# A graph network kernel's opening: two load queues, products of zeros on TensorE, and another order of weight halves and statistics

**Trace summary.** How to read it: one execution, slowest core, us unless ns; L and a number is a source line. 1 busy time by engine, 2 the same in 40 slices (tenths; PEclk the granted TensorE clock), 3 DMA queues, 4 the chain that set the end, 5 groups by cost and what they waited for, 6 DMA issues and landing times.

```text
span 1748.0 us, 37398 instructions
## 1 busy us (share of the span) xinstructions
PE 1721.0 (98%) x11776; PEld 1709.8 (98%) x11776; DVE 1435.3 (82%) x3939; ACT 1023.0 (59%) x2158; POOL 734.9 (42%) x933
## 2 busy tenths in 40 slices
PE   7999999999999999999999999999999999999996
PEld 7999999999999999999999999999999999999996
DVE  6888888888888888888878888888888888888886
ACT  5565555556555655565655566656565655656564
POOL 4655566555656555668712221222212122211222
PEclk9999999999999999999999999999999999999998
DMA  5110111111111101121222101222011220212210
GB/s 203 44 59 30 60 48 60 42 32 58 51 57 53 49 30 60 51 97 43 72 64 64 61 29 45 66 63 66 24 50 61 66 63 24 66 45 66 63 42 19
DMA packets 82103, 98.16 MB, mean 56 GB/s; under 512 B 5152, under 2 KB 80416, under 8 KB 82080
## 3 DMA queue, kind: packets, MB, share of 16 engines
q1 hardware_dynamic: 82080, 97.87, 17.5%
HBM read 72.69 MB, written 25.17 MB: 56 GB/s over the span
## 4 chain that ended last, share of the span: by engine, by line
PE 96%; POOL 1%; ACT 1%; DVE 1%; issue 1%; DMA 1%; SPq 0%; ACTq 0%; DVEq 0%; POOLq 0%
PE n_ps_w L71 11%; PE n_ps_w L81 11%; PE n_ps_w L76 11%; PE n_ps_wh L71 8%; PE n_ps_wh L76 8%; PE n_ps_wh L1030 8%; PE n_ps_ctx L76 4%; PE n_ps_ctx L81 4%; PE n_ps_lin L76 4%; PE n_ps_lin L81 4%; PE n_ps_lin L71 4%; PE n_ps_ctx L71 4%; PE n_ps_u L1051 3%; PE n_ps_u L1052 3%; PE n_ps_u L357 3%; PE n_ps_u L1053 3%
## 5 line engine op out<-in xcount | busy, mean ns | idle before, releaser
L548 POOL TENSOR_TENSOR n_proj_lo<-n_proj,n_proj_hi 128x384 fp32r<-128x384 f32 x256 | 260.7, 1021 | 62.0 <-ACT n_proj_hi L471 61.8
L1215 POOL TENSOR_TENSOR n_c_sigma<-n_c_var,n_half 128x2 f32<-128x2 f32 x64 | 44.5, 695 | 566.3 <-DVE n_c_var L1317 566.3
L71 PE MATMUL n_ps_w<-n_w_hi,hT_halves 128*128 128x384 f32 x1152 | 271.6, 343 | 1.2 <-ACT n_ident_r L533 1.2
L81 PE MATMUL n_ps_w<-n_w_lo,hT_halves 128*128 128x384 f32 x1152 | 262.7, 335 | 0.0
L76 PE MATMUL n_ps_w<-n_w_hi,hT_halves 128*128 128x384 f32 x1152 | 262.6, 335 | 0.0
L471 ACT ACTIVATE n_proj_hi<-n_proj 128x384 fp32r<-128x384 f32 x256 | 133.0, 519 | 165.8 <-DVE n_proj L732 164.7
L732 DVE TENSOR_TENSOR n_proj<-n_ps_w,row 128x384 f32<-128x384 f32 x256 | 142.1, 555 | 83.4 <-PE n_ps_w L81 78.4
L76 PEld LDWEIGHTS n_ps_w<-n_w_hi,hT_halves 128*128 128x128 f32 x1152 | 206.1, 188 | 0.0
L81 PEld LDWEIGHTS n_ps_w<-n_w_lo,hT_halves 128*128 128x128 f32 x1152 | 206.0, 188 | 0.0
L71 PEld LDWEIGHTS n_ps_w<-n_w_hi,hT_halves 128*128 128x128 f32 x1152 | 194.9, 189 | 1.5 <-ACT n_ident_r L533 1.5
L1151 ACT ACTIVATE n_wh_hi<-n_ps_wh 128x512 fp32r<-128x512 f32 x192 | 113.4, 591 | 95.5 <-PE n_ps_wh L1030 95.2
(11 more groups left out here) (144 smaller groups left out, 4790.2 us busy)
## 6 DMA issues: line engine op xcount, KB each, us to landing
x_in<-x SPq DMA_DIRECT2D x64, 384.0 KB, 4.3
x_res<-x SPq DMA_DIRECT2D x64, 384.0 KB, 3.6
x<-x_out SPq DMA_DIRECT2D x32, 384.0 KB, 2.8
out<-x_out SPq DMA_DIRECT2D x32, 384.0 KB, 2.8
adj_in<-adj SPq DMA_DIRECT2D x64, 128.0 KB, 3.9
n_w_raw<-weights SPq DMA_DIRECT2D x9, 576.0 KB, 6.5
adjT<-adj_t SPq DMA_DIRECT2D x32, 128.0 KB, 2.5
row<-rows SPq DMA_DIRECT2D x12, 192.0 KB, 8.4
```

Source lines behind the costliest of these rows:

```text
L71: pe.matmul(out, a_hi, b_hi, start=(i == 0), stop=False)
L81: last = pe.matmul(out, a_hi, b_lo, start=False, stop=(i == len(pairs) - 1))
L548: pool.tensor_tensor(proj_lo[:, b, m], proj[:, b, m], proj_hi[:, b, m].bitcast(F32), ALU.subtract).then_inc(proj_lo_ready, 1)
```

**Old kernel.**

| what | value |
| --- | --- |
| device time, median of 3 | 1749.73 us (1749.31 to 1750.05) |
| the profiled execution: its own time, its span | 1749.79 us, 1748.0 us |
| TensorE busy | 1721.0 us, 98% of the span |
| x of the first group landed, VectorE's statistics begin | 3.86 us |
| relu that writes the high half of hT, ScalarE | at 9.57 us, 0.81 us |
| low half of hT, VectorE | at 10.94 us, 0.95 us |
| third weight's high half, ScalarE | at 13.43 us, 1.16 us |
| `ident_r`, ScalarE | at 14.50 us, 0.29 us |
| low half of a weight, VectorE | 1.36 us |
| scores, six products, on the chain at 29.78 us | 0.71 us |

**Task.**

```python
h = jnp.maximum(_layernorm(x, axis=-1), 0.0)
# per layer of the first block
u = jnp.einsum('bid,bjd->bij', h, h) / temper
a = jax.nn.softmax(u, axis=-1)
delta = a * adjacency_matrix
attn = delta / (jnp.sum(delta, axis=-1, keepdims=True) + 1e-10)
hl = h @ wl.T + b_l
hs = h @ ws.T + b_s
hr = h @ wr.T + b_r
ctx = jnp.einsum('bij,bjd->bid', attn * upper, hl) + diag_a[..., None] * hs + jnp.einsum('bij,bjd->bid', attn * lower, hr)
o = (ctx - mean) / jnp.sqrt(var + LN_EPS) * g + beta
h = jax.nn.relu(o)
```

**Patch.** The first loads are issued by SyncE and ScalarE, each on its own queue; `const` comes in two parts. GpSimd writes zeros to `ident_r`, and TensorE multiplies them 18 times ahead of the first transposes and 6 times behind them, before ScalarE writes the rounded identity there. ScalarE makes the high half of weight 0 ahead of the first normalisation, that of weight 2 behind the cross scores' copy, and that of weight 4 at the end of step 0. VectorE makes the low halves of weights 2 and 3 within step 0; the latter was GpSimd's.

```diff
--- before.py
+++ after.py
@@ -223,7 +223,7 @@
         adj_loaded = [sem(f"adj_loaded{s}") for s in range(STREAMS)]
         x1_stored = shared.x1_stored
         w_hi_ready, w_lo_ready = sem("w_hi_ready"), sem("w_lo_ready")
-        half_ready = sem("half_ready")
+        half_ready, zeros_ready, zeros_used = sem("half_ready"), sem("zeros_ready"), sem("zeros_used")
         o_ready, oT_psum, hT_ready = sem("o_ready"), sem("oT_psum"), sem("hT_ready")
         hT_hi_ready, hT_lo_ready = sem("hT_hi_ready"), sem("hT_lo_ready")
         u_cross_ready, mirror_psum, ident_r_ready = sem("u_cross_ready"), sem("mirror_psum"), sem("ident_r_ready")
@@ -276,12 +276,11 @@
                 return sp.dma_start(row[:, r, :], rows[r:r + 1, :].partition_broadcast(P))
 
             load_x(0, 0)
-            sp.dma_start(const[:], consts).then_inc(ident_loaded, 16)
-            for i in range(3):
-                load_weights(i)
-                load_row(i).then_inc(first_rows_loaded, 16)
+            load_weights(0)
+            load_x(0, 1)
+            load_weights(2)
             load_adj(0, 0)
-            load_x(0, 1)
+            sp.dma_start(const[:, C_UPPER:, :], consts[:, C_UPPER:, :]).then_inc(first_rows_loaded, 16)
             sp.dma_start(col[:], columns).then_inc(rows_loaded, 16)
             load_adj(0, 1)
             for i in range(3, 6):
@@ -415,8 +414,18 @@
                 if not last:
                     scores(it, k + 1)
 
+            def multiply_zeros(times):
+
+                zeros = ident_r[:].unsqueeze(1).to_broadcast([P, 4, S])
+                for _ in range(times):
+                    last = pe.matmul(ps_w[:, 0, :], ident_r[:], zeros, start=True, stop=True)
+                last.then_inc(zeros_used, 1)
+
+            pe.wait_ge(zeros_ready, 1)
+            multiply_zeros(18)
             pe.wait_ge(ident_loaded, 16)
             transpose_o(0, 0, first=True)
+            multiply_zeros(6)
             scores(0, 0)
             pe.wait_ge(ident_r_ready, 1)
             step(0, 0, first=True)
@@ -510,8 +519,6 @@
                     c_normalise(it, k - 1)
                 proj_high(it, k, 1, LEFT)
                 denominator(it, k)
-                if first:
-                    weights_high(4)
                 proj_high(it, k, 1, RIGHT)
                 act.wait_ge(aT_ready, after(it, k, 1, 1))
                 act.activation(aT_hi[:], aT[:], ACT.Copy).then_inc(aT_hi_ready, 1)
@@ -525,14 +532,20 @@
                 if not last:
                     copy_cross(it, k + 1)
 
+
+            act.dma_start(const[:, C_IDENT, :], consts[:, C_IDENT, :]).then_inc(ident_loaded, 16)
+            act.dma_start(raw[1], weights[1]).then_inc(w_loaded[1], 16)
+            for r in range(3):
+                act.dma_start(row[:, r, :], rows[r:r + 1, :].partition_broadcast(P)).then_inc(first_rows_loaded, 16)
+            weights_high(0)
             x_normalise(0, 0)
-            weights_high(0)
             relu_hT(0, 0)
             weights_high(1)
-            weights_high(2)
+            act.wait_ge(zeros_used, 2)
             act.activation(ident_r[:], ident, ACT.Copy).then_inc(ident_r_ready, 1)
             copy_cross(0, 0)
-            step(0, 0, first=True, split=(5,))
+            weights_high(2)
+            step(0, 0, first=True, split=(4, 5))
             act.wait_ge(rows_loaded, 16 * (1 + ROWS - 3))
             with act.Fori(0, iters - 2) as it:
                 for k in (1, 2, 3, 4):
@@ -597,14 +610,9 @@
                 proj_low(it, k, 0, RIGHT)
                 if k in (2, 3):
                     x_power(it, k)
-                if first:
-                    weights_low(3, (0,))
                 proj_low(it, k, 1, LEFT)
-                if first:
-                    weights_low(3, (1,))
                 proj_low(it, k, 1, RIGHT)
                 if first:
-                    weights_low(3, (2,))
                     weights_low(4)
                     weights_low(5, (0,))
                 if k in (3, 4):
@@ -614,6 +622,7 @@
                     weights_low(i)
                 c_power(it, k)
 
+            pool.memset(ident_r[:].bitcast(F32), 0.0).then_inc(zeros_ready, 1)
             pool.memset(minus_half[:], -0.5).then_inc(half_ready, 1)
             pool.wait_ge(half_ready, 1)
             x_power(0, 0)
@@ -744,9 +753,12 @@
                 dve.wait_ge(aT_hi_ready, after(it, k, 1, 1))
                 dve.tensor_tensor(aT_lo[:], aT[:], aT_hi[:].bitcast(F32), ALU.subtract).then_inc(aT_lo_ready, 1)
 
-            def step(it, k):
+            def step(it, k, first=False):
                 proj_bias(it, k, 0)
                 score_max(it, k)
+                if first:
+                    x_shift_of(0, 1)
+                    weights_low(2)
                 if k in (1, 2):
                     x_stats_of(it, k + 1, 0)
                 proj_bias(it, k, 1)
@@ -755,6 +767,8 @@
                 proj_bias(it, k, 3)
                 mask_attn(it, k)
                 attn_diagonal(it, k)
+                if first:
+                    weights_low(3)
                 if k in (2, 3):
                     x_shift_of(it, k)
                 attn_low(it, k)
@@ -794,14 +808,12 @@
             weights_low(0)
             hT_low(0, 0)
             weights_low(1)
-            weights_low(2)
             for b in range(G):
                 x_stats_of(0, 1, b)
             x_mean_of(0, 1)
             x_var_of(0, 1)
-            x_shift_of(0, 1)
-            dve.wait_ge(first_rows_loaded, 16 * 3)
-            step(0, 0)
+            dve.wait_ge(first_rows_loaded, 16 * (3 + 1))
+            step(0, 0, first=True)
             dve.wait_ge(rows_loaded, 16 * (1 + ROWS - 3))
             with dve.Fori(0, iters - 1) as it:
                 for k in (1, 2, 3, 4):
```

**Predicted.** TensorE was taken to set the time, with the gain limited to the opening, up to the context product. An earlier, faster first projection saves 3.5 us, 3.2 after give-back: 1749.7 - 3.2 = 1746.5 us, range 1745.2 to 1748.5.

**After the run.** Change in run time: -0.21%.

The changed kernel took 1746.31 us (median of 15 runs, 1745.85 to 1746.76), against 1750.08 us (1749.31 to 1750.62) for the kernel before on the same chips: a ratio of 0.9979, 95% interval 0.9972 to 0.9986, or 3.77 us less. The profiled execution took 1746.31 us, with a span of 1744.3 us. The forecast was 1746.5 us. The time lies next to it, but for reasons that are only partly those forecast.

A forecast was written before the change was run, and what follows sets the result against it.

The forecast's parts named there:

- the opening is settled at the context product: Opening: its end is the context product's wait for VectorE's low attention half, ending near 24.5 instead of 27.77 us.
- the first projection runs at full pace: First projection's three passes: with the zeros they run at the later pace instead of half pace, giving back 1.5 us.
- the first projection starts 2.0 us earlier: Opening: earlier weight 0, quick transposes and quick scores bring the first projection to about 12.8 us, 2.0 earlier.
- VectorE's added halves give back some 0.3 us: First step: VectorE's low halves of weights 2 and 3 give some back, leaving 3.2 us of 3.5.
- Everything behind it is unchanged work: All after the context product's wait in the opening: unchanged work, so the 3.2 us saved there is the whole gain.
- The way to the other side: Opening: weight 0 lands only at 8.4, TensorE cools before the transposes; the step ends 0.8 us later, at 1750.5 us.

**Why the prediction was right in its total, and wrong in two of its terms.**

The forecast was 1746.5 us (1745.2 to 1748.5), and 1746.31 us were measured. The 3.77 us have two main causes. 2.22 us come in the opening, and 2.06 of them are gone without the zeros (0.16 are left, which is within the scatter between the openings of two executions): the zeros bring TensorE to the full clock ahead of the first projection once the new order lets that projection follow the scores without a gap. Neither works alone: the zeros in the kernel before changed nothing (1749.71 us against 1749.72). The other 1.5 us come in the second block, from VectorE's program having become one instruction longer. The opening was forecast as 3.2 us, the second block as nothing; that the total came out next to the forecast is luck, as the two errors cancelled.

- **That the opening is settled at the context product, where TensorE waits for VectorE's low half of the attention,** held for the place and hardly for the wait. That product's second pass started at 25.55 us instead of 27.77, and from there to 843 us the lead stayed at 2.19 us. But only 0.41 us of wait stood there before, and 0.17 now. What settles the time is when TensorE starts its first projection and at which pace it works from there; in the kernel before with the zeros alone, and in the changed kernel without the second zeros, it waited there for nothing and was as late as 27.88 and 27.40 us.
- **That the first projection runs at full pace, worth 1.5 us,** held: 1.59 us instead of 3.05. Without any zeros the changed kernel's first projection took 18.13 - 15.25 = 2.88 us, the context product's second pass started at 27.61 us, and it took 1748.13 us, against 1749.72 for the kernel before beside it. The reason that I gave was too simple, though. The 18 zeros at the head do not carry the clock over the 3.4 us of idling behind them to the first projection: it fell to 0.50 near 11 us. It was back shortly after 14, with the six behind the transposes in place. Without those six it was back only at about 19 us, that second pass started at 27.40, and the kernel took 1747.52 us. The Trainium skill ("TensorE: Matmul & The Clock Gate", What's actually happening) says that the half clock is the default and that activity releases it; the granted clock here goes between 0.50 and 1.00 in that sense.
- **That the first projection starts 2.0 us earlier, near 12.8,** failed: it started at 14.51, 0.33 us earlier. This is the mis-sized term. Three things made it up. Weight 0 landed later than estimated, and its half started at 7.66 instead of 6.9; x came later too (4.69, 3.86 before), and the normalised x was ready at 10.0 instead of 9.3. The six zeros, which the sum put at nothing, took 2.85 us at the half clock and kept the scores from starting at 12.9, when their input was ready; they started at 13.41. And the scores ran partly at the half clock, 1.26 us instead of half of 1.62. I had not asked what the clock does while TensorE waits for x.
- **That VectorE's added halves give back some 0.3 us** held in kind and was over-sized: the low half of weight 3 runs from 22.70 to 24.90 us and keeps VectorE from the attention's low half, which could start at 23.10. TensorE waits 0.17 us for it. From the first projection's start to that second pass the changed kernel needs 11.04 us, where 11.7 had been forecast and 12.93 were needed before.
- **"Everything behind it is unchanged work"** failed. The work is unchanged, its time isn't. Before, the low half of `dT` (the exponential of the second block's scores times the adjacency) started 0.21 us after its high half ended at one step of each turn of the second block, and 0.10 us now; TensorE's passes behind it came some 0.08 us a turn sooner, and 0.3 us in the first turn, 1.5 us in all. The kernel before with nothing but one tiny VectorE instruction more at its head took 1748.11 us instead of 1749.72 and had 0.10 us there, its second block 1.46 us shorter. The trace shows the place and the size, the run shows the cause; by what mechanism it comes about no run shows. The Trainium skill ("Runtime: NRT & Kernel Launch", Instruction fetch mechanics) says that engines fetch their instructions ahead in order and that a taken branch can break this; whether such a fetch is what VectorE waits for here, no trace shows.
- **The way to the other side** (late weights, a TensorE that has cooled before the transposes, 1750.5 us) did not come about, but part of it did: TensorE cooled just behind the transposes. With the zeros alone in the kernel before, cooling cost the whole gain: 1749.71 us against 1749.72, with the clock at 0.50 from 13 to beyond 19 us, as TensorE idled 1.73 us ahead of the scores and 1.74 us behind them.

**What to carry to other kernels.**

Products that only keep TensorE busy paid here only where they reached the first real work on the path without a gap: look for idle stretches between them and it, and read the granted clock at the start of that work, not at the end of the warming. Work that fills a gap may hold back what follows by 0.4 us and still be worth some 1.6. A wait that ends last is not yet what the time hangs on: compare its length (0.41 us here) with what the change is to save (3.2). And a difference of 0.1% in a part that a change doesn't touch can come from one instruction more or less ahead of a loop: compare the starts of the same products along the whole trace, and try one idle instruction more, before a gain is put down to the change's idea.

**What the runs showed that I had not expected.**

One instruction more ahead of VectorE's loops is worth 1.5 to 1.6 us of 1750 here, through a start that comes 0.1 us sooner once per turn.

Zeros with idle stretches behind them did not merely fail to help; the full clock came back later than without any. In the kernel before the second projection's first pass took 0.76 us, with the zeros added alone 1.27 us. In the changed kernel it took 0.74 us without any zeros, and 1.27 us with only the 18 at the head. These are single traces, but both pairs agree.

The granted clock in the rows can't be read before the first change that the record holds. Windows of TensorE in the changed kernel without zeros:

```profile
15.00:17.00 2.00, 2.00 (x9) 1.00 1.02 412
17.00:19.00 2.00, 2.00 (x10) 1.00 1.02 370
```

The rows say 1.00 throughout, but a projection's pass takes 1.16 us at 15.25, just as without the second zeros at 14.43, where the rows say 0.50. The kernel before shows 1.00 ahead of its slow first projection as well. The durations tell the level where the record has no change yet. The Trainium skill ("TensorE: Matmul & The Clock Gate", Seeing it yourself) warns that the trace's clock events are not fully to be trusted. Here only the rows ahead of the first event mislead; behind it rows and durations agree, as in the changed kernel without the second zeros, where a pass takes 1.16 us at 0.50 and 0.68 us at 1.00.
